# Half and whole expert items in turn, and the first expert row added by two other engines

**Profiler page.** One profiled execution on the slowest core, in us unless ns is written; L12 is line 12 of the kernel. 1 busy time (PEld: TensorE's weight loads), 2 busy tenths in 40 slices (PEclk: granted clock), 3 DMA queues, 4 the chain that ended last, 5 costly groups with the idle time before them and its releaser, 6 DMA issues. The chain is left out here.

```text
span 1851.4 us, 42785 instructions
## 1 busy us (share of the span) xinstructions
PE 1582.6 (85%) x14180; PEld 1226.7 (66%) x14181; DVE 1260.9 (68%) x4515; ACT 834.6 (45%) x1592; POOL 883.0 (48%) x1227
## 2 busy tenths in 40 slices
PE   2778899999994688989999989998268899999996
PEld 2657799999782345555555555555257799999785
DVE  6887433333259489999999999999968533333256
ACT  3666544444333344444444444444453344444442
POOL 1216444444312467777777777777310244454300
PEclk9988899999995799999999999999569999999998
DMA  9600222222226289999999999999434121111136
GB/s 186 236 1 32 78 91 93 99 96 94 83 92 210 62 231 231 241 234 241 234 234 226 243 241 232 235 232 230 114 98 205 30 69 60 65 64 58 52 104 179
DMA packets 207171, 270.11 MB, mean 146 GB/s; under 512 B 78448, under 2 KB 185456, under 8 KB 202672
## 3 DMA queue, kind: packets, MB, share of 16 engines
q1 hardware_dynamic: 191744, 226.00, 46.4%
q0 software_dynamic: 15280, 42.24, 7.2%
HBM read 147.86 MB, written 120.32 MB: 145 GB/s over the span
## 5 line engine op out<-in xcount | busy, mean ns | idle before, releaser
L575 PE MATMUL psum<-work,expert_weights 128*128 128x256 f16 (+1 forms) x5280 | 602.8, 269 | 27.4 <-DVE work L1042 16.0
L575 PEld LDWEIGHTS psum<-work,expert_weights 128*128 (+1 forms) x5280 | 500.8, 99 | 98.2 <-issue 22.1
L1378 PE MATMUL psum<-gate_weights,work 128*128 128x272 f16 (+1 forms) x3840 | 481.1, 270 | 7.0 <-POOL work L1661 3.7
L1378 PEld LDWEIGHTS psum<-gate_weights,work 128*128 128x128 f16 x3840 | 314.5, 98 | 120.5 <-issue 62.8
L1042 DVE SCALAR_TENSOR_TENSOR work<-work,psum 128x512 f32<-128x512 f32 (+1 forms) x220 | 143.5, 652 | 343.1 <-ACT work L797 342.8
L1148 POOL DMA_INDIRECT work<-token_rows,tokens_of_slots x142 | 139.8, 985 | 370.5 <-PE psum L496 269.6
L590 PE MATMUL psum<-expert_weights,work 128*128 (+1 forms) x2472 | 306.4, 273 | 7.0 <-issue 5.0
L1733 DVE TENSOR_REDUCE work<-psum 128x8 bf16<-128x136 f32 x1024 | 294.4, 290 | 25.6 <-PE psum L1378 25.6
L797 ACT ACTIVATE work<-psum 128x512 f32<-128x512 f32 (+1 forms) x220 | 124.9, 568 | 336.6 <-PE psum L575 336.2
L1049 DVE TENSOR_TENSOR work<-work 128x512 f16<-128x512 f32 (+1 forms) x220 | 158.6, 721 | 159.1 <-ACT work L804 159.1
L590 PEld LDWEIGHTS psum<-expert_weights,work 128*128 128x128 f16 x2472 | 235.5, 98 | 36.5 <-issue 8.4
(11 more groups left out here) (193 smaller groups left out, 1490.0 us busy)
## 6 DMA issues: line engine op xcount, KB each, us to landing
gates<-expert_weights SPq DMA_DIRECT2D x128, 576.0 KB, 6.6
expert_weights<-gates SPq DMA_DIRECT2D x128, 576.0 KB, 7.3
work<-expert_outputs SPq DMA_DIRECT2D x64, 256.0 KB, 3.4
expert_weights<-in_w SPq DMA_DIRECT2D x18, 512.0 KB, 10.8
split_weights<-expert_weights SPq DMA_DIRECT2D x18, 512.0 KB, 2.7
expert_weights<-split_weights SPq DMA_DIRECT2D x1, 9216.0 KB, 36.9
token_rows<-gate_weights SPq DMA_DIRECT2D x2, 4096.0 KB, 14.8
expert_weights<-in_W_a POOLq DMA_DIRECT2D x17, 256.0 KB, 4.5
```

Source lines behind the costliest of these rows:

```text
L575: last = pe.matmul(ps[:, h, c * ITEM:c * ITEM + width], g.wf[:, bass.ds(wbase + off, P)], xt[par][:, lx, k, 0:width], start=(i == 0), stop ...
L1378: last = pe.matmul(out, left[:, l, k], right[r][:, k], start=(i == 0), stop=(i == 5))
```

**Timings so far.**

| what | value |
| --- | --- |
| time, median of 3 | 1854.03 us (1853.29 to 1858.15) |
| profiled execution: time, span | 1853.33 us, 1851.4 us |
| busy, share of the span | TensorE 85%, VectorE 68%, GpSimd 48%, ScalarE 45% |
| granted TensorE clock, mean | 0.951 of full speed |
| longest shares of the chain that ended last | TensorE 18%, VectorE 5% |
| VectorE in the slice of the end of the first part (555 to 602 us) | 9 tenths, TensorE 4 tenths, 210 GB/s |
| a GpSimd addition of 128x512 f32 in the attention (L1639) | 1324 ns |

**Reference program.**

```python
def ffn(x):                                   # x: 4096 tokens x 256
    shared_out = (silu(x @ sw1) * (x @ sw3)) @ sw2
    rw, sel = top_k(x @ router_w.T + experts_bias, 2)      # 8 experts, two of them for a token
    rw = softmax(rw)
    moe_out = sum(rw[k] * expert(sel[k], x) for k in (0, 1))   # expert e: (silu(x @ w1[e]) * (x @ w3[e])) @ w2[e]
    return moe_out + shared_out

x = x + 0.5 * ffn(layernorm(x))
x = x + attention(layernorm(x))               # gates = softmax(h @ W_a.T), a scan over time, W_out
x = x + 0.5 * ffn(layernorm(x))
```

**Modification.** The number of items stays. Behind 25 whole sparse items half and whole ones now take turns, beginning with a half and ending with a whole one. In the first part ScalarE scales the first expert row of each fetched tile in its buffer and GpSimd adds it to x; VectorE scales and adds the second row alone. ScalarE's high halves and GpSimd's weight loads from the fifth on are interleaved with this work. The index tables behind the order of the items change along. In the diff below the blocks of TensorE, ScalarE, VectorE and GpSimd follow each other in this order.

```diff
+MIXED = WHOLE - HALVES
...
+        def is_half(n):
+            return MIXED <= n < SPARSE and n % 2 == 1
+
+        def width_of(n):
+            return P if is_half(n) else ITEM
+
         def transfers(n):
-            return 2 * 16 * (min(n, WHOLE + n % 2) // 2) + 16 * (max(n - WHOLE, 0) // 2)
+            return sum(16 if is_half(m) else 32 for m in range(n % 2, n, 2))
 
         def columns_of(n):
-            return range(2 * n, 2 * n + 2) if n < WHOLE else range(WHOLE + n, WHOLE + n + 1)
+            if n < MIXED:
+                return range(2 * n, 2 * n + 2)
+            place_of = (n - MIXED) // 2
+            if is_half(n):
+                return range(2 * WHOLE + place_of, 2 * WHOLE + place_of + 1)
+            return range(2 * (MIXED + place_of), 2 * (MIXED + place_of) + 2)
...
+        late_items = SHARED - early
+        tiles_per_item = 3 if first else 4
...
+            def whole_ahead(n):
+                sparse_rows(early + n, (early + n) // 2, 0)
+                load_expert(n, 0)
+
             def half_ahead(n):
-                half_rows(n)
-                load_expert(n, n % 2)
+                half_rows(early + n, transfers(n + 2))
+                load_expert(n, 1)
...
-            with pe.Fori(0, (HALVES - 3) // 2) as q:
-                m = 2 * q + WHOLE + 1
+            with pe.Fori(0, HALVES - 1) as q:
+                m = 2 * q + MIXED
...
-                item(early + m, 1, cur, before, half_of_even, lambda: pe.wait_ge(y_sp, m - 2), P, P)
-                item(early + m + 1, 0, expert(0), cur, half_of_odd, lambda: pe.wait_ge(y_sp, m - 1), P, P)
+                item(early + m, 1, cur, before, whole_behind_half, lambda: pe.wait_ge(y_sp, m - 2), P, ITEM)
+                item(early + m + 1, 0, expert(0), cur, half_behind_whole, lambda: pe.wait_ge(y_sp, m - 1), ITEM, P)
...
+            def scale_first(t):
+                r = t % FETCHES
+                act.wait_ge(gat_in[r], 16 * (t // FETCHES + 1))
+                mine = gat[r][:, 0:D]
+                act.activation(mine, mine, ACT.Copy, scale=g.cw[:, t:t + 1]).then_inc(first_scaled, 1)
+
-            for m in range(1, SHARED - early):
-                item(gi + m, 1 - m % 2, m < SHARED - early - 1, nothing)
+            for m in range(1, late_items):
+                item(gi + m, 1 - m % 2, m < late_items - 1, nothing)
+                if first:
+                    for t in range(tiles_per_item * (m - 1), tiles_per_item * m):
+                        scale_first(t)
             if first:
                 act.wait_ge(t_done, SHARED + SPARSE)
                 act.wait_ge(y_out[0], scatters[0])
                 act.wait_ge(y_out[1], scatters[1])
-                for n in range(len(g.gates.groups)):
-                    g.gates.high(act, n)
+                done = 0
+                for t in range(tiles_per_item * (late_items - 1), TILES):
+                    scale_first(t)
+                    if done < len(g.gates.groups):
+                        g.gates.high(act, done)
+                        done += 1
...
             def combine(t):
                 r = t % FETCHES
                 dve.wait_ge(gat_in[r], 16 * (t // FETCHES + fetched_earlier) + 16)
-                for k in range(2):
-                    xs = g.x2[:, t * D:(t + 1) * D]
+                xs = g.x2[:, t * D:(t + 1) * D]
+                if first:
+                    dve.wait_ge(first_added, t + 1)
+                    dve.scalar_tensor_tensor(out=xs, in0=gat[r][:, D:2 * D], scalar=g.cw[:, t + TILES:t + TILES + 1], in1=xs,
+                                             op0=ALU.mult, op1=ALU.add).then_inc(added, 2)
+                for k in () if first else range(2):
...
-                for n in range(len(g.gates.groups)):
+                loaded = 4
+                for n in range(loaded):
                     g.gates.load(pool, n)
+                for t in range(TILES):
+                    pool.wait_ge(y_sh, t // 2 + 1)
+                    pool.wait_ge(first_scaled, t + 1)
+                    xs = g.x2[:, t * D:(t + 1) * D]
+                    pool.tensor_tensor(xs, gat[t % FETCHES][:, 0:D], xs, ALU.add).then_inc(first_added, 1)
+                    if t >= tiles_per_item * (late_items - 1) and loaded < len(g.gates.groups):
+                        g.gates.load(pool, loaded)
+                        loaded += 1
```

More of the change, by code:

```diff
@@ L130, in constants @@
         c = NE + SHARED
-        pool.iota(g.iota_i[:, c:c + WHOLE], pattern=[[1, WHOLE]], base=0, channel_multiplier=0).then_inc(self.made, 1)
-        pool.iota(g.iota_i[:, c + WHOLE:c + SPARSE + 1], pattern=[[1, (HALVES + 1) // 2], [0, 2]], base=WHOLE,
+        pool.iota(g.iota_i[:, c:c + MIXED], pattern=[[1, MIXED]], base=0, channel_multiplier=0).then_inc(self.made, 1)
+        pool.iota(g.iota_i[:, c + MIXED + 1:c + SPARSE:2], pattern=[[1, HALVES]], base=MIXED,
+                  channel_multiplier=0).then_inc(self.made, 1)
+        pool.iota(g.iota_i[:, c + MIXED:c + SPARSE + 1:2], pattern=[[1, (HALVES + 1) // 2], [0, 2]], base=WHOLE,
                   channel_multiplier=0).then_inc(self.made, 1)
@@ L150, in copies @@
         g = self.g
-        dve.wait_ge(self.made, 14)
+        dve.wait_ge(self.made, 15)
         c = NE + SHARED + RANKS
@@ L437, in ffn @@
         if first:
-            w_saved, stat, new_stat = map(sem, ("w_saved", "stat", "new_stat"))
+            w_saved, stat, new_stat, first_scaled, first_added = map(sem, (
+                "w_saved", "stat", "new_stat", "first_scaled", "first_added"))
             var_ok, std, r_rows, r_t, r_xt, r_hi, r_lo, r_mm = map(sem, (
@@ L555, in sparse_rows, with half_rows @@
                 transposes(lambda c: rows[par].bitcast(F16)[:, c:c + P], tbank[0], t_done)
[L557 to L560, removed]
+            def half_rows(gi, sent):
+                pe.wait_ge(rows_sp[1], sent)
+                pe.wait_ge(xt_ok, gi)
+                transposes(lambda c: rows[1].bitcast(F16)[:, c:c + P], tbank[0], t_done, 1)
             def up(gi, par, h, wbase, width):
@@ L656, in _ @@
                 before = cur
-            with pe.Fori(0, (WHOLE - 4) // 2) as q:
+            with pe.Fori(0, (MIXED - 5) // 2) as q:
                 n = 2 * q + 3
@@ L671, in _ @@
                 item(gi + 1, 0, expert(0), cur, ahead_of_odd, lambda: pe.wait_ge(y_sp, n - 1))
+            def whole_ahead(n):
+                sparse_rows(early + n, (early + n) // 2, 0)
+                load_expert(n, 0)
             def half_ahead(n):
-                half_rows(n)
-                load_expert(n, n % 2)
-            n, gi = WHOLE - 1, early + WHOLE - 1
+                half_rows(early + n, transfers(n + 2))
+                load_expert(n, 1)
+            n, gi = MIXED - 2, early + MIXED - 2
@@ L678, in _ @@
             before, cur = expert(0), expert(1)
-            item(gi, 1, cur, before, lambda: half_ahead(WHOLE), lambda: pe.wait_ge(y_sp, n - 2))
+            item(gi, 1, cur, before, lambda: whole_ahead(n + 1), lambda: pe.wait_ge(y_sp, n - 2))
             before, cur = cur, expert(0)
-            item(gi + 1, 0, cur, before, lambda: half_ahead(WHOLE + 1), lambda: pe.wait_ge(y_sp, n - 1), P)
-            with pe.Fori(0, (HALVES - 3) // 2) as q:
-                m = 2 * q + WHOLE + 1
+            item(gi + 1, 0, cur, before, lambda: half_ahead(n + 2), lambda: pe.wait_ge(y_sp, n - 1))
@@ L684, in _, with whole_behind_half @@
+            with pe.Fori(0, HALVES - 1) as q:
+                m = 2 * q + MIXED
                 before, cur = expert(0), expert(1)
[L686 to L689, removed]
+                def whole_behind_half():
+                    sparse_rows(early + m + 1, q + (early + MIXED + 1) // 2, 0)
@@ L690, in half_of_even, with half_behind_whole @@
                     load_expert(m + 1, 0)
[L692 to L695, removed]
+                def half_behind_whole():
+                    half_rows(early + m + 2, q * 16 + transfers(MIXED + 4))
                     load_expert(m + 2, 1)
-                item(early + m, 1, cur, before, half_of_even, lambda: pe.wait_ge(y_sp, m - 2), P, P)
@@ L699, in _ @@
-                item(early + m + 1, 0, expert(0), cur, half_of_odd, lambda: pe.wait_ge(y_sp, m - 1), P, P)
+                item(early + m, 1, cur, before, whole_behind_half, lambda: pe.wait_ge(y_sp, m - 2), P, ITEM)
+                item(early + m + 1, 0, expert(0), cur, half_behind_whole, lambda: pe.wait_ge(y_sp, m - 1), ITEM, P)
             n, gi = SPARSE - 2, early + SPARSE - 2
             before, cur = expert(0), expert(1)
-            item(gi, 1, cur, before, lambda: half_ahead(n + 1), lambda: pe.wait_ge(y_sp, n - 2), P, P)
+            item(gi, 1, cur, before, lambda: whole_ahead(n + 1), lambda: pe.wait_ge(y_sp, n - 2), P, ITEM)
@@ L703, in _ @@
             last_e = expert(0)
             g0 = gi + 2
-            item(gi + 1, 0, last_e, cur, lambda: shared_rows(g0, early), lambda: pe.wait_ge(y_sp, n - 1), P, P)
```

(29 more changed lines are left out.)

**Forecast.** TensorE was taken to bound the sparse items and VectorE the first part's end; 1854 - 23 - 7.5 + 0.5 = 1824 us, 8 times in 10 between 1814 and 1839 us.

**Outcome.** Change in run time: -1.1%.

The kernel with the change took 1834.39 us (median of 4 runs, 1833.91 to 1834.82), the kernel before 1856.09 us beside it: ratio 0.9886, 95% interval 0.9871 to 0.9900. It is faster by 1.1%, and less so than forecast. The profiled execution of the kernel after spans 1832.2 us, that of the kernel before 1851.4 us, 19.2 us more.

The account below looks back on a forecast made before the run.

Parts of the forecast that it names:

- That the half items have slack to win: Sparse items of both expert parts: half behind half takes 6.4 us each because TensorE waits for the ScalarE and VectorE chain.
- 11.7 us in either part: Sparse items, alternating: six halves fall from 6.4 to 5.5 us, six wholes from 8.1 to 7.0 us; 23 us in both parts.
- That gathered and stored rows keep up: Condition of the sparse items' gain: a pair of items needs six indirect transfers in 12.5 us.
- 7.5 us at the end of the first part: VectorE sets the pace over 23 tiles; one 0.48 us addition leaves each, 11 us at most, two thirds expected.
- the turn-round of the four fetch buffers: End of first part: buffers wait for ScalarE, GpSimd and VectorE, and must turn round at 1.65 us a tile.
- An exposed microsecond for the second scatter: End of first part: the last sparse item, now whole, puts a second scatter ahead of the fetches; may cost a microsecond.

**Why the prediction was right in its direction and high in its gain.**

The main cause of the gain is that half items no longer stand in a row: with the new order alone, and the old end of the first part, the kernel took 1841.53 us beside 1853.89 us. In a row each half item took 6.4 us, because TensorE's instructions came too slowly: the number of the expert is loaded into a register and the weights' addresses are worked out from it, by extra instructions among the products, and a product then came every 81 to 90 ns, while one of 128 columns lasts 56 ns. A whole item's products of 256 columns last 109 ns; that these let the instructions get ahead is an inference, and it fits that the half item behind a row of whole ones ran at 56 ns with the same addresses. With constant addresses in the half items alone, and nothing else changed but a loop written out (which by itself left the time at 1852.02 us), the old order took 1831.64 us instead of 1855.19 us beside it, and a half item 4.2 us. The load of the register went away together with the address instructions, so which of the two cost how much is not shown by a run; of the 11.0 us that the register cost the first part's half items in a row, the traces put 7.6 us where the address instructions stand and 3.0 us where the load stands.

Below, the sparse stretch runs from the 26th sparse item, where the order begins to differ, to the end of the shared item behind the last sparse one, once in either part, and the closing stretch from there to the attention. With constant addresses the old and the new order need the same time for the sparse stretch, 95.9 and 96.2 us; the new order gains only what the register costs.

- **That the half items have slack to win: right, with the wrong reason.** The prediction put their 6.4 us down to waits for ScalarE and VectorE. With the old order and the half items' loop written out, ScalarE waited 18.1 us for TensorE there and TensorE, by the profile, not at all for it, and single products in an unbroken group ran slow, which no wait between engines explains. That its remedy worked was in part luck: had those waits set the pace, constant addresses would have changed nothing, and in fact they make the old order as good as the new.
- **11.7 us in either part, 7.8 and 7.7 us measured.** This is the step that failed most. It took the one half item behind a long row of whole ones (5.5 us) as the price of every half item behind a whole one. In TensorE's loop over the alternating items a single whole item does not give lead enough for both the jump back and the half item, which takes 6.3 to 6.8 us. With this loop written out the sparse stretches lose a further 4.7 and 3.9 us, and the kernel takes 1825.70 us, near the forecast of 1824 us. With the jump put ahead of the whole item the kernel took 1831.58 us, no faster beyond the noise; with constant addresses and the jump kept it fell to 1823.29 us. Either one taken away removes the loss, so they seem to draw on one supply of instructions, and only together are they too much.
- **That gathered and stored rows keep up: right.** With the loop written out TensorE waits for nothing in the stretch.
- **7.5 us at the end of the first part: 5.5 us in the trace, and 5.6 us of the kernel's time when tried alone.** The prediction looked to the turn-round of the four fetch buffers. What was lost was lost on VectorE: its fused addition went from 479 to 652 ns because GpSimd's addition runs beside it, 5.5 us over 32 tiles. With GpSimd's addition cut to one column, and every transfer and wait kept, the fused addition took 476 ns, the closing stretch 69.6 us instead of 76.9 us, and the kernel 1829.30 us. Where the two did not hold each other up, a tile took 1.63 us, as forecast (1.65 us). The closing stretch by itself is not sharp: four kernels with the same instructions there took 74.8 to 78.3 us for it.
- **An exposed microsecond for the second scatter: about the size, the cause not shown.** With the new order alone the closing stretch was 1.0 us longer.

Together: 23 + 7.5 - 0.5 = 30 us were forecast and 21.7 us were measured, in the traces 15.5 us in the sparse stretches and 5.5 us in the closing one. The time, 1834.39 us, lies inside the range of 1814 to 1839 us, near its upper end.

Open is why half items in the first part lose a little more than in the second (3.9 to 4.1 us from the first up products to the second ones behind the jump, against 3.7 to 4.1 us). The register's loads were longer in the first part's alternating items (up to 0.67 us, median 0.55 us, against a median of 0.30 us), which may be it; neither this nor whether the 1.0 us is the scatter's was tried.

**What to carry to other kernels.**

Before a row of short matmuls is put down to the engines that feed it, look into one unbroken group: if single products come slower than the same shape elsewhere at the same clock, suspect the instruction stream. Here register addresses, a loop's jump and short products shared it. Then leaving out address calculations can be worth more than a new order: in the old order it took 24.6 us off the two sparse stretches, where the new order took off 15.5 us (the kernel with constant addresses leaves out the choice of the expert, so that figure is a bound and no finished change). Writing a loop out helped only where jump, register and short products met: 8.6 us over the alternating items, and nothing clear of the noise over the half items in a row (1852.02 us). And work moved from VectorE to GpSimd is not free for VectorE: additions with two SBUF operands on both engines held each other up here, so count a part of what was moved as kept.

**What the runs showed of the hardware that I had not expected.**

In half items in a row, products with a register in their weight address came every 81 to 90 ns, and every 56 ns without (24 products in 1.95 to 2.17 us against 1.34 us). Between whole items the same addresses cost nothing: products of 256 columns came every 109 ns without a gap, and a half item behind a row of whole ones ran at 56 ns. A loop's jump on TensorE cost nothing between whole items alone (8.3 us each, dense) or with constant addresses. Over alternating half and whole items with register addresses it cost 0.6 to 1.0 us a pass in front of the half item, and 0.4 to 1.2 us a pass in front of the whole one, half of that or more in the half item.

A load of a register on TensorE took 0.30 us mostly and up to 0.91 us (median 302 ns, longest 905 ns in the kernel before), and it vanished from the program when nothing used the register. VectorE's fused addition and GpSimd's addition, both reading two SBUF operands, held each other up: 0.8 to 1.9 us for the one instead of 0.48 us, or 0.90 to 1.00 us for the other instead of 0.71 to 0.78 us.
